# Scans over two columns of the state at once, with the initial state in a leading column, and GpSimd's product in two signalled halves

## The chip, the cores and the metric

The kernel runs on one core of a Trainium2 chip. The core has the engines PE (matmul), DVE (VectorE), ACT (ScalarE), POOL (GpSimd) and SP (SyncE, which here only issues DMAs). The metric is the time of one execution on the device in microseconds, the median of several runs.

## The reference

Eight batches of 256 tokens with 512 features go through an RWKV-like layer and then through a cross attention with 32 query heads and 8 key heads. The part that the change touches is the recurrence of the first layer, with 32 heads of size 16:

```
def step(s, rkvw):
    r_t, k_t, v_t, w_t = rkvw
    a = k_t[:, :, :, None] * v_t[:, :, None, :]
    out = jnp.einsum('bhk,bhkd->bhd', r_t, u * a + s)
    return (a + w_t[:, :, :, None] * s, out)
```

`w = exp(-exp(time_decay + tanh(x5_w @ decay_w1) @ decay_w2))`, and `s` begins as `s0`, taken from the context input. The output at a token uses the state before that token's own `k v`; the term with `u` (the bonus) is computed apart.

## The kernel before, in words

All weights stay in SBUF. Each engine runs a loop of passes; pass (b, a) does the first layer of batch b together with the attention of batch a = b - 1. The first pass has only b = 0, and the last only a = 7, so seven passes carry both. Data of the recurrence lie feature-major: 128 partitions are 8 heads x 16 k's, C = 4 chunks cover the 512 features, and T = 256 tokens lie along the columns.

**Ahead of the units (`before`).** PE, DVE, POOL and ACT make five mixed inputs one after the other and project them to v, k, decay, r and gate (`VS`, `KS`, `WS`, `RS`, `GS`). ACT copies v, k and r out of PSUM and makes the decay `wT` with two exponentials (lines 468 and 470). SP writes v to a scratch in DRAM and reads it back spread over the partitions into `AB`. DVE computes r u k (line 646) for the bonus; PE multiplies it by `hones` (line 919) and then finishes the gate's projection (line 829); ACT takes its tanh (line 478), and DVE finishes the gate (line 656).

**Units.** The 16 d's of a head are cut in groups of DH = 4: UNITS = 16 units of one chunk and four d's each. Per unit:

- SP loads the unit's v into `AB[:, u % 3]`, 512 KB (line 211), once unit u - 3 has been scanned.
- POOL multiplies it by k, 1024 columns, in place (line 376, signal `kv`).
- DVE copies the initial state into column 0 of four rows of `S[:, u % 2]` (line 665) and runs four scans of 255 columns, state = w * state + k v, each with its d's initial state as scalar operand (line 669).
- The rows are multiplied by r: in passes with an attention two d's by DVE (line 678) and two by POOL (line 384, signal `y_low`); in the first pass three by DVE and one by POOL (`DL`).
- PE sums over k with `pick` (line 938, `reduce`, signal `red`), which frees `S[:, u % 2]` for unit u + 2.

**Attention.** In step i of a pass DVE forms the maxima of four heads' scores out of PSUM (line 720, four instructions with an accumulator; one input in PSUM, the mask in SBUF; called a score group below), ACT the exponentials (488), PE the turns (960) and sums (980), ACT the copy between (495); every fourth step carries a division on DVE (730, 731).

**Order.** Each engine follows its own program, and semaphores join them. In step i DVE does the score group i, then `recurrence(b, i)` (from i = 2 on; units 0 and 1 are scanned ahead), then `times_r(b, i)`. POOL does k product u and then, for u of 1 and above, the product by r of unit u - 1. PE does scores i + 1, turns i, sums i, reduce i - 1. SP issues all DMAs in one order.

After the units of a pass, `wT` also holds the attention's keys in high and low part (lines 544, 545, 776) on the way to DRAM.

Of the kernel before, what the change touches and what calls it, by code (L numbers as in the profile page):

```python
# [6 lines left out]
F32R = mybir.dt.float32r  # L7
ALU = mybir.AluOpType
# [6 lines left out]
P = 128  # L15
# [9 lines left out]
DL = {True: 1, False: 2}  # L25
# [25 lines left out]
    w2_ps=10, x5m=5, x5=5, x5_high=1, proj_ps=5, hid=1, z_ps=1, proj=5, gate=1,  # L51
    ruk=1, bonus_ps=1, bonus=1, kv=UNITS, scan=2 * UNITS, y=UNITS, y_low=UNITS, red=UNITS, att=C,
# [9 lines left out]
def build(nc, d):  # L62

    ctx = ExitStack()
    with ctx:
# [31 lines left out]
        kT, vT, rT, wT = (sb(n, [P, C, T]) for n in ("kT", "vT", "rT", "wT"))  # L97
# [91 lines left out]
        def _(sp):  # L189
# [13 lines left out]
            def unit_in(b, u):  # L203

                c, q = divmod(u, NQ)
                if u >= NAB:
                    if past(b, "scan", 2 * (u - NAB + 1)):
                        sp.wait_ge(sem["scan"], count(b, "scan", 2 * (u - NAB + 1)))
                        alone()
# [5 lines left out]
            def body(b, a):  # L215
# [39 lines left out]
                if b is not None:  # L255
# [17 lines left out]
                if b is not None:  # L273
# [4 lines left out]
                    sp.wait_ge(sem["y_low"], count(b, "y_low", UNITS))  # L278
                    alone()
# [9 lines left out]
                    sp.dma_start(kscr.rearrange("a p t -> p a t"), wT[:, 1:3, :]).then_inc(sem["k_out"], 16)  # L289
# [23 lines left out]
        def _(pool):  # L313
# [30 lines left out]
            const(gp.memset(hid[:], 0.0))  # L344
            const(gp.memset(vaug[:], 1.0))
# [11 lines left out]
            def body(b, a):  # L357
                st.start()
                if b is not None:
# [9 lines left out]
                    dl = DL[a is None]  # L369
# [38 lines left out]
        def _(act):  # L408
# [20 lines left out]
            def before(b, a):  # L429
# [35 lines left out]
                if past(b, "k_out", 0):  # L465
                    act.wait_ge(sem["k_out"], count(b, "k_out", 0))
# [41 lines left out]
            def body(b, a):  # L508
# [22 lines left out]
                if b is not None:  # L531
# [12 lines left out]
                    st.then(sc.activation(wT[:, 0, :], ps[:, 2, 0:T], ACT.Identity, bias=vec[:, BK_COL:BK_COL + 1]))  # L544
                    sc.copy(wT[:, 1, :].bitcast(F32R), wT[:, 0, :]).then_inc(sem["k_hi"], 1)
# [12 lines left out]
        def _(dve):  # L558
# [57 lines left out]
            def before(b, a):  # L616
# [23 lines left out]
                dve.wait_ge(sem["s0_in"], count(b, "s0_in", 16))  # L640
                dve.wait_ge(sem["proj"], count(b, "proj", WS + 1))
                recurrence(b, 0, DL[a is None])

# [475 lines left out]
```

## Time and profile before

| | us |
|---|---|
| median of 3 runs | 1889.31 (1884.92 to 1893.89) |
| the profiled execution | 1892.48 |
| its span | 1890.7 |
| busy: PE / DVE / ACT / POOL | 1365.5 / 1255.0 / 605.7 / 683.4 |

Busy time counts an instruction from its recorded start to its recorded end, whatever it does in between. The profile's page also has a chain that ended last: 35% of it lies on DVE and 27% on PE, and 24% is issue, time in which the engine waited for nothing that the profile shows. The largest single groups are the scans of line 669, 512 instructions with 382.7 us, and POOL's product of line 376, 128 with 305.1 us.

### The profile page before, as it was taken

To read this page: it belongs to the slowest core of one execution; us is meant where nothing else is said; L and a number is where in the kernel's file an instruction comes from. 1 tells how busy PE (TensorE), PEld (TensorE's weight loads), DVE (VectorE), ACT (ScalarE), POOL (GpSimd) and SP (SyncE) were. 2 spreads that over 40 slices of the span, in tenths; PEclk is the share of its full clock that TensorE was granted. 3 is DMA by queue.
4 is the path that set the end of the run, shared out by engine and by line. 5 is a ranking of instruction groups with operands and counts; after the bars stand their busy time and mean duration, and the time that the engine had idled before them with its cause. 6 is when DMAs were issued, how large, how long until landed. Compare 5 with 4: busy or idle time off the path is not lost.

```text
span 1890.7 us, 21311 instructions
## 1 busy us (share of the span) xinstructions
PE 1365.5 (72%) x7040; PEld 869.1 (46%) x7040; DVE 1255.0 (66%) x2648; ACT 605.7 (32%) x1158; POOL 683.4 (36%) x384
## 2 busy tenths in 40 slices
PE   6525886688776886768866888668866688668475
PEld 5303563356544564335733455335643356334242
DVE  3797359853798449964499537984399744995042
ACT  2001224422344134432144223441234331443063
POOL 2561135421553234522355114541345213551101
PEclk9756998799878998799987998889987998879788
DMA  8232242225221262222522252212622216222400
GB/s 321 75 85 56 45 95 75 60 33 103 77 80 34 52 118 67 79 40 58 96 77 56 39 100 75 78 45 52 114 63 79 42 51 107 73 62 40 81 3 11
DMA packets 69313, 136.82 MB, mean 72 GB/s; under 512 B 7248, under 2 KB 46416, under 8 KB 67920
## 3 DMA queue, kind: packets, MB, share of 16 engines
q1 hardware_dynamic: 69200, 135.35, 31.0%
q8 instruction: 66, 1.08, 0.2%
q14 instruction: 47, 0.39, 0.1%
HBM read 116.46 MB, written 18.87 MB: 72 GB/s over the span
## 4 chain that ended last, share of the span: by engine, by line
DVE 35%; PE 27%; issue 24%; ACT 7%; POOL 6%; DMA 1%; DVEq 0%; POOLq 0%; SPq 0%; ACTq 0%
DVE S L669 11%; PE ps L829 9%; DVE S L665 8%; PE ps L836 7%; DVE xab L720 6%; DVE S L678 3%; PE ps L960 3%; PE ps L980 3%; POOL xab L367 3%; ACT PT L495 2%; ACT xab L488 2%; PE ps L919 2%; DVE tok L646 2%; PE ps L844 1%; POOL at_t L401 1%
## 5 line engine op out<-in xcount | busy, mean ns | idle before, releaser
L669 DVE TENSOR_TENSOR_SCAN S<-wT,s,AB 128x255 f32<-128x255 f32 x512 | 382.7, 806 | 22.8 <-POOL AB L376 22.8
L384 POOL TENSOR_TENSOR S<-S,rT 128x512 f32<-128x512 f32 (+1 forms) x128 | 199.5, 1559 | 414.2 <-DVE S L669 414.2
L488 ACT ACTIVATE xab<-xab,nmax 128x256 f32<-128x256 f32 x512 | 218.7, 499 | 369.2 <-DVE nmax L720 369.2
L376 POOL TENSOR_TENSOR AB<-AB,kT 128x1024 f32<-128x1024 f32 x128 | 305.1, 2386 | 0.0
L960 PE MATMUL ps<-ident,xab 128*128 128x128 f32 x1024 | 172.5, 323 | 133.8 <-ACT PT L495 132.9
L720 DVE CUSTOM_DVE_ANT_0 xab<-ps,sx_t 128x256 f32<-128x256 f32 x512 | 185.3, 416 | 52.5 <-PE ps L949 22.0
L938 PE MATMUL ps<-S,pick 128*32 128x256 f32 x1024 | 125.1, 489 | 129.2 <-POOL S L384 129.2
L960 PEld LDWEIGHTS ps<-ident,xab 128*128 128x128 f32 x1024 | 139.0, 167 | 162.0 <-ACT xab L488 112.4
L631 DVE SCALAR_TENSOR_TENSOR xab<-ps,vec,sx_t 128x256 f32<-128x256 f32 x160 | 66.3, 478 | 175.9 <-PE ps L881 175.9
L665 DVE COPY S<-s 128x4 f32<-128x4 f32 x128 | 180.7, 1412 | 1.5 <-PE ps L938 0.5
L980 PE MATMUL ps<-PT,vaug_t 128*32 128x256 f32 x1024 | 173.2, 469 | 8.2 <-ACT PT L495 5.9
L367 POOL TENSOR_TENSOR xab<-xab,xnT_t 128x1024 f32<-128x1024 f32 (+1 forms) x40 | 82.2, 2056 | 263.3 <-DVE xab L631 263.3
L495 ACT COPY PT<-ps 128x1024 f32<-128x1024 f32 x128 | 127.7, 998 | 63.9 <-PE ps L980 63.4
L352 POOL TENSOR_TENSOR rs<-ve,half 128x1 f32<-128x1 f32 (+1 forms) x40 | 27.2, 680 | 316.7 <-DVE ve L585 236.9
L938 PEld LDWEIGHTS ps<-S,pick 128*32 128x32 f32 x1024 | 33.2, 124 | 187.8 <-issue 125.7
L980 PEld LDWEIGHTS ps<-PT,vaug_t 128*32 128x32 f32 x1024 | 61.4, 127 | 73.9 <-issue 46.6
L829 PE MATMUL ps<-xab,WvT 128*128 128x256 f32 x256 | 70.8, 446 | 27.7 <-POOL xab L367 27.7
L678 DVE TENSOR_TENSOR S<-S,rT 128x512 f32<-128x512 f32 (+1 forms) x128 | 89.3, 698 | 0.0
L949 PE MATMUL ps<-K,Q 64*128 64x256 f32 x512 | 69.5, 358 | 26.3 <-issue 24.8
L811 DVE SCALAR_TENSOR_TENSOR rT<-rT,ps 128x512 f32<-128x512 f32 x16 | 11.0, 688 | 112.7 <-PE ps L836 112.7
L836 PE MATMUL ps<-Wo,xab 128*128 128x512 f32 x128 | 72.4, 720 | 17.9 <-ACT xab L530 17.9
L949 PEld LDWEIGHTS ps<-K,Q 64*128 64x128 f32 x512 | 43.0, 211 | 90.1 <-issue 75.1
(132 smaller groups left out, 2143.3 us busy)
## 6 DMA issues: line engine op xcount, KB each, us to landing
AB<-v_scratch SPq DMA_DIRECT2D x128, 512.0 KB
Q<-q_scratch SPq DMA_DIRECT2D x64, 256.0 KB, 10.0
K<-k_scratch SPq DMA_DIRECT2D x64, 128.0 KB, 5.5
x_in_t<-in_x SPq DMA_DIRECT2D x8, 512.0 KB, 3.4
v_scratch<-vT SPq DMA_DIRECT2D x32, 128.0 KB, 4.8
rT<-in_ctxT SPq DMA_DIRECT2D x8, 512.0 KB, 3.1
q_scratch<-kT SPq DMA_DIRECT2D x8, 512.0 KB, 3.0
q_scratch<-rT SPq DMA_DIRECT2D x8, 512.0 KB, 3.2
```

Of the source, the lines that this page charges most:

```text
L376: gp.tensor_tensor(ab, ab, kT[:, c:c + 1, :].to_broadcast([P, DH, T]), ALU.mult).then_inc(sem["kv"], 1)
L384: gp.tensor_tensor(state, state, rT[:, c:c + 1, :].to_broadcast([P, dl, T]), ALU.mult).then_inc(sem["y_low"], 1)
L488: ins = sc.activation(SM[:, (i + 1) % 2, h, :], SM[:, (i + 1) % 2, h, :], ACT.Exp, scale=-1.0, bias=nmax[:, i % 2, h:h + 1])
L495: sc.copy(PT[:], tm["D"]).then_inc(sem["pt"], 1)
L665: vv.tensor_copy(S[:, u % 2, :, 0], begin)
L669: ins = vv.tensor_tensor_scan(S[:, u % 2, k, 1:T], wT[:, c, 0:T - 1], AB[:, u % NAB, k, 0:T - 1], begin[:, k:k + 1], ALU.mult, ALU.add)
L720: ins = vv.tensor_tensor_reduce(out=SM[:, (i + 1) % 2, h, :], in0=sps, in1=mask[:, i // KVH, :], scale=-1.0, scalar=3.0e38, op0=ALU.add, o ...
L829: ins = mm(out[:, c, :], w[:, k, c * P:(c + 1) * P], x[:, k, :], start=(k == 0), stop=(k == C - 1))
L836: ins = mm(out[:, i, :], x[:, k, i * P:(i + 1) * P], w[:, k, :], start=(k == 0), stop=(k == C - 1))
L938: ins = mm(out[32 * k:32 * k + 32, :], pick[:, 24 - 8 * q:56 - 8 * q], S[:, u % 2, k, :], start=False, stop=(q == NQ - 1))
L960: ins = nc.tensor.transpose(ps[:, 6 + t, h * P:(h + 1) * P], SM[:, i % 2, h, t * P:(t + 1) * P], ident[:])
L980: ins = mm(ps[at_:at_ + 32, 5, side * T:side * T + T], vaug[:, t, kv, :], PT[:, t, h * T:h * T + T], start=(t == 0), stop=(t == 1))
```

## The change

- `vT` gets a leading column of zeros (`v1`, 257 columns per chunk), and SP writes columns 0 to 255 to the scratch, so that `AB` holds the v of the token before.
- The decay is kept twice in `w2[:, c, 0:2, :]`, shifted by a token, with a zero in column 0 of each copy. One scan over 512 columns then covers two d's: at each column 0 the zero decay drops what came before, and the initial state is added from `AB`.
- POOL multiplies by k in two halves of two d's, 2 x 255 columns each, copies the two initial states into column 0 (`tensor_copy`, 2 columns), and signals after each half. DVE's first scan waits for the first half alone. POOL waits for `s0_in`, which DVE did before.
- The copy of line 665, POOL's product by r and `y_low` are gone; DVE's `times_r` covers all four d's, 1024 columns, and waits for the unit's last scan.
- ACT makes the decay of each chunk with one exponential from PSUM and two from SBUF, 255 columns each, with a signal `w` per chunk, which DVE's first scan and PE's gate projection wait for.
- The attention's keys pass through `S[:, 0]` in place of `wT`; the wait for their write to DRAM moves from ACT to DVE's first scan of a pass.

```diff
-    ruk=1, bonus_ps=1, bonus=1, kv=UNITS, scan=2 * UNITS, y=UNITS, y_low=UNITS, red=UNITS, att=C,
+    ruk=1, bonus_ps=1, bonus=1, w=C, kv=2 * UNITS, scan=UNITS, y=UNITS, red=UNITS, att=C,
...
-        kT, vT, rT, wT = (sb(n, [P, C, T]) for n in ("kT", "vT", "rT", "wT"))
+        kT, rT = (sb(n, [P, C, T]) for n in ("kT", "rT"))
+        v1 = sb("vT", [P, C, T + 1])
+        vT = v1[:, :, 1:T + 1]
+        w2 = sb("wT", [P, C, 2, T])
...
-                                     vT[32 * k:32 * k + 32, :, :]).then_inc(sem["v_out"], 16)
+                                     v1[32 * k:32 * k + 32, :, 0:T]).then_inc(sem["v_out"], 16)
...
-                    sp.wait_ge(sem["y_low"], count(b, "y_low", UNITS))
-                    alone()
...
+            const(gp.memset(v1[:], 0.0))
+            const(gp.memset(w2[:], 0.0))
...
-                    for u in range(UNITS + 1):
-                        if u < UNITS:
-                            pool.wait_ge(sem[f"vb{u % NAB}_in"], count(b, f"vb{u % NAB}_in", 16 * (u // NAB + 1)))
-                            ab, c = AB[:, u % NAB, :, :], u // NQ
-                            gp.tensor_tensor(ab, ab, kT[:, c:c + 1, :].to_broadcast([P, DH, T]),
-                                             ALU.mult).then_inc(sem["kv"], 1)
-                        if u >= 1:
-
-                            if u == 1:
-                                pool.wait_ge(sem["proj"], count(b, "proj", RS + 1))
-                            pool.wait_ge(sem["scan"], count(b, "scan", 2 * u))
-                            state, c = S[:, (u - 1) % 2, 0:dl, :], (u - 1) // NQ
-                            gp.tensor_tensor(state, state, rT[:, c:c + 1, :].to_broadcast([P, dl, T]),
-                                             ALU.mult).then_inc(sem["y_low"], 1)
+                    pool.wait_ge(sem["s0_in"], count(b, "s0_in", 16))
+                    for u in range(UNITS):
+                        c, q = divmod(u, NQ)
+                        ab = AB[:, u % NAB, :, :]
+                        pool.wait_ge(sem[f"vb{u % NAB}_in"], count(b, f"vb{u % NAB}_in", 16 * (u // NAB + 1)))
+                        for k in range(0, DH, 2):
+                            gp.tensor_tensor(ab[:, k:k + 2, 1:T], ab[:, k:k + 2, 1:T],
+                                             kT[:, c:c + 1, 0:T - 1].to_broadcast([P, 2, T - 1]), ALU.mult)
+                            gp.tensor_copy(ab[:, k:k + 2, 0],
+                                           s0[:, c, q * DH + k:q * DH + k + 2]).then_inc(sem["kv"], 1)
...
                 for c in range(C):
-                    ins = sc.activation(wT[:, c, :], fm["A"][:, c, :], ACT.Exp, bias=vcol("time_decay", c))
-                st.then(ins)
-                sc.activation(wT[:], wT[:], ACT.Exp, scale=-1.0).then_inc(sem["proj"], 1)
+                    st.did(sc.activation(w2[:, c, 1, 1:T], fm["A"][:, c, 0:T - 1], ACT.Exp, bias=vcol("time_decay", c)))
+                for c in range(C):
+                    st.wait(but=C - 1 - c)
+                    sc.activation(w2[:, c, 0, 1:T], w2[:, c, 1, 1:T], ACT.Exp, scale=-1.0)
+                    sc.activation(w2[:, c, 1, 1:T], w2[:, c, 1, 1:T], ACT.Exp, scale=-1.0).then_inc(sem["w"], 1)
...
-                vv.tensor_copy(S[:, u % 2, :, 0], begin)
-                dve.wait_ge(sem["kv"], count(b, "kv", u + 1))
-                for part in (range(dl, DH), range(dl)):
-                    for k in part:
-                        ins = vv.tensor_tensor_scan(S[:, u % 2, k, 1:T], wT[:, c, 0:T - 1], AB[:, u % NAB, k, 0:T - 1],
-                                                    begin[:, k:k + 1], ALU.mult, ALU.add)
-                    ins.then_inc(sem["scan"], 1)
+                for k in range(0, DH, 2):
+                    dve.wait_ge(sem["kv"], count(b, "kv", 2 * u + k // 2 + 1))
+                    ins = vv.tensor_tensor_scan(S[:, u % 2, k:k + 2, :].rearrange("p d t -> p (d t)"),
+                                                w2[:, c, :, :].rearrange("p d t -> p (d t)"),
+                                                AB[:, u % NAB, k:k + 2, :].rearrange("p d t -> p (d t)"),
+                                                0.0, ALU.mult, ALU.add)
+                ins.then_inc(sem["scan"], 1)
...
-                dve.wait_ge(sem["scan"], count(b, "scan", 2 * u + 1))
-                state = S[:, u % 2, dl:DH, :]
-                vv.tensor_tensor(state, state, rT[:, c:c + 1, :].to_broadcast([P, DH - dl, T]),
+                dve.wait_ge(sem["scan"], count(b, "scan", u + 1))
+                state = S[:, u % 2, :, :]
+                vv.tensor_tensor(state, state, rT[:, c:c + 1, :].to_broadcast([P, DH, T]),
                                  ALU.mult).then_inc(sem["y"], 1)
...
-                pe.wait_ge(sem["y_low"], count(b, "y_low", u + 1))
```

## Rows read from the trace of the kernel before

**Rows 1.** The profile's page, its head: span and instructions.

```profile
span 1890.7 us, 21311 instructions
```

**Rows 2.** Windows: length, busy time by engine (instructions), PE clock, DMA share, GB/s.

```profile
946.25:1033.14 86.89, 57.58 (x408) 32.53 (x408) 86.82 (x196) 40.62 (x79) 48.90 (x26) 0.82 0.26 71
```

**Rows 3.** Timeline of DVE, one step: start us, us, line, operation, tiles.

```profile
959.50 0.41 DVE L720 CUSTOM_DVE_ANT_0 xab<-ps,sx_t 128x256 f32<-128x256 f32 x1
...
960.88 2.19 DVE L665 COPY S<-s 128x4 f32<-128x4 f32 x1
962.98 2.66 DVE L669 TENSOR_TENSOR_SCAN S<-wT,s,AB 128x255 f32<-128x255 f32 x4
965.55 0.66 DVE L678 TENSOR_TENSOR S<-S,rT 128x512 f32<-128x512 f32 x1
966.14 0.41 DVE L720 CUSTOM_DVE_ANT_0 xab<-ps,sx_t 128x256 f32<-128x256 f32 x1
```

**Rows 4.** Timeline of POOL, before and in the same step.

```profile
943.64 1.28 POOL L384 TENSOR_TENSOR S<-S,rT 128x512 f32<-128x512 f32 x1 [8.50 <-DVE S L669]
...
959.08 1.64 POOL L384 TENSOR_TENSOR S<-S,rT 128x512 f32<-128x512 f32 x1 [2.68 <-DVE S L669]
960.67 2.36 POOL L376 TENSOR_TENSOR AB<-AB,kT 128x1024 f32<-128x1024 f32 x1
```

**Rows 5.** Timelines of DVE at a pass's first unit.

```profile
926.41 2.83 DVE L669 TENSOR_TENSOR_SCAN S<-wT,s,AB 128x255 f32<-128x255 f32 x1 [2.31 <-POOL AB L376]
...
931.08 4.73 DVE L646 SCALAR_TENSOR_TENSOR tok<-rT,vec,kT 128x256 f32<-128x256 f32 x4
935.74 0.41 DVE L720 CUSTOM_DVE_ANT_0 xab<-ps,sx_t 128x256 f32<-128x256 f32 x1
```

**Rows 6.** DVE's groups in 946.25 to 1033.14: busy us, mean ns | idle before.

```profile
L669 DVE TENSOR_TENSOR_SCAN S<-wT,s,AB 128x255 f32<-128x255 f32 x52 | 34.6, 723 | 0.0
...
L720 DVE CUSTOM_DVE_ANT_0 xab<-ps,sx_t 128x256 f32<-128x256 f32 x56 | 20.3, 415 | 0.0
L678 DVE TENSOR_TENSOR S<-S,rT 128x512 f32<-128x512 f32 x14 | 9.3, 663 | 0.0
...
L731 DVE TENSOR_TENSOR at_t<-sx_t,rc 128x256 f32<-128x256 f32 x2 | 4.3, 2155 | 0.1
```

**Rows 7.** Timeline of POOL there: the k products of units 0 and 1.

```profile
924.03 4.66 POOL L376 TENSOR_TENSOR AB<-AB,kT 128x1024 f32<-128x1024 f32 x2
```

**Rows 8.** Timeline of DVE, one step of the first pass.

```profile
77.07 0.72 DVE L665 COPY S<-s 128x4 f32<-128x4 f32 x1
77.70 4.70 DVE L669 TENSOR_TENSOR_SCAN S<-wT,s,AB 128x255 f32<-128x255 f32 x4
82.33 0.93 DVE L678 TENSOR_TENSOR S<-S,rT 128x768 f32<-128x768 f32 x1
83.18 0.69 DVE L665 COPY S<-s 128x4 f32<-128x4 f32 x1
```

**Rows 9.** POOL's smallest instructions over the whole span, by shape.

```profile
L352 POOL TENSOR_TENSOR rs<-ve,half 128x1 f32<-128x1 f32 x32 | 21.6, 675 | 236.9 <-DVE ve L585 236.9
...
L325 POOL MEMSET half<- 128x2 f32 x1 | 0.1, 100 | 0.0
```

**Rows 10.** Windows: a stretch in which one `AB` load moves.

```profile
932.60:936.60 4.00, 0.73 (x2) 0.64 (x3) 4.00 (x8) 0.00 (x0) 2.54 (x2) 0.74 0.48 131
```

**Rows 11.** Timeline of PE: the bonus matmuls, and what they waited for.

```profile
935.87 3.78 PE L919 MATMUL ps<-tok,hones 128*128 128x256 f32 x8 [4.74 <-DVE tok L646]
```

**Rows 12.** Timeline of ACT: the decay's first exponentials, the copy of r.

```profile
919.11 1.57 ACT L468 ACTIVATE wT<-ps,vec 128x256 f32<-128x256 f32 x4 [2.08 <-PE ps L908]
...
927.27 1.01 ACT L474 COPY rT<-ps 128x1024 f32<-128x1024 f32 x1 [5.50 <-PE ps L829]
```

**Rows 13.** Timeline of PE at the start of the span.

```profile
8.26 1.97 PE L844 MATMUL ps<-ident,tok 128*128 128x128 f32 x8 [8.26 <-DMA mw<-in_mw]
```

**Rows 14.** Windows: a stretch inside 946.25 to 1033.14 with PE at half clock.

```profile
996.00:1009.60 13.60, 10.87 (x58) 6.64 (x58) 13.57 (x30) 6.74 (x14) 8.25 (x5) 0.50 0.29 80
```

More of the change, by code:

```diff
@@ L24 @@
 DH = 4
-DL = {True: 1, False: 2}
 NQ = HS // DH
@@ L50 @@
     var=2 * TT, rstd=2 * TT, xn=2 * TT, xT_ps=2, xnT=2 * C, xm=C, m1_ps=2, th=10,
-    w2_ps=10, x5m=5, x5=5, x5_high=1, proj_ps=5, hid=1, z_ps=1, proj=5, gate=1,
-    ruk=1, bonus_ps=1, bonus=1, kv=UNITS, scan=2 * UNITS, y=UNITS, y_low=UNITS, red=UNITS, att=C,
+    w2_ps=10, x5m=5, x5=5, x5_high=1, proj_ps=5, hid=1, z_ps=1, proj=4, gate=1,
+    ruk=1, bonus_ps=1, bonus=1, w=C, kv=2 * UNITS, scan=UNITS, y=UNITS, red=UNITS, att=C,
     att_ps=TT, cen=TT, sq=TT, gn_var=TT, gn_dev=TT, cenr=TT, aT_ps=1, aT=C, attg=1, wo_ps=TT, x1=1,
@@ L206, in unit_in @@
                 if u >= NAB:
-                    if past(b, "scan", 2 * (u - NAB + 1)):
-                        sp.wait_ge(sem["scan"], count(b, "scan", 2 * (u - NAB + 1)))
+                    if past(b, "scan", u - NAB + 1):
+                        sp.wait_ge(sem["scan"], count(b, "scan", u - NAB + 1))
                         alone()
@@ L288, in body @@
                         alone()
-                    sp.dma_start(kscr.rearrange("a p t -> p a t"), wT[:, 1:3, :]).then_inc(sem["k_out"], 16)
+                    sp.dma_start(kscr.rearrange("a p t -> p a t"), S[:, 0, 1:3, :]).then_inc(sem["k_out"], 16)
                     sp.wait_ge(sem["k_out"], count(b, "k_out", 16))
@@ L543, in body @@
                         act.wait_ge(s_w2, 16 * N_LATE)
-                    st.then(sc.activation(wT[:, 0, :], ps[:, 2, 0:T], ACT.Identity, bias=vec[:, BK_COL:BK_COL + 1]))
-                    sc.copy(wT[:, 1, :].bitcast(F32R), wT[:, 0, :]).then_inc(sem["k_hi"], 1)
+                    st.then(sc.activation(S[:, 0, 0, :], ps[:, 2, 0:T], ACT.Identity, bias=vec[:, BK_COL:BK_COL + 1]))
+                    sc.copy(S[:, 0, 1, :].bitcast(F32R), S[:, 0, 0, :]).then_inc(sem["k_hi"], 1)
                     shifted(b, 2, fm["A"], "ln2_w", "ln2_b", prev[:, :, 0:1])
@@ L639, in before @@
                                          ALU.add).then_inc(sem["x5_high"], 1)
-                dve.wait_ge(sem["s0_in"], count(b, "s0_in", 16))
-                dve.wait_ge(sem["proj"], count(b, "proj", WS + 1))
-                recurrence(b, 0, DL[a is None])
-                dve.wait_ge(sem["proj"], count(b, "proj", RS + 1))
+                dve.wait_ge(sem["w"], count(b, "w", C))
+                if past(b, "k_out", 0):
+                    dve.wait_ge(sem["k_out"], count(b, "k_out", 0))
+                recurrence(b, 0)
+                dve.wait_ge(sem["proj"], count(b, "proj", RS))
                 for c in range(C):
@@ L749, in body @@
                         if 2 <= i < UNITS:
-                            recurrence(b, i, DL[a is None])
+                            recurrence(b, i)
                         if i < UNITS:
-                            times_r(b, i, DL[a is None])
+                            times_r(b, i)
                         if i == 0:
@@ L775, in body @@
                     dve.wait_ge(sem["k_hi"], count(b, "k_hi", 1))
-                    vv.tensor_tensor(wT[:, 2, :].bitcast(F32R), wT[:, 0, :], wT[:, 1, :],
+                    vv.tensor_tensor(S[:, 0, 2, :].bitcast(F32R), S[:, 0, 0, :], S[:, 0, 1, :],
                                      ALU.subtract).then_inc(sem["k_lo"], 1)
@@ L898, in before @@
                         pe.wait_ge(sem["th"], count(b, "th", 10))
-                    if j >= 2:
+                    if j == GS:
+                        pe.wait_ge(sem["w"], count(b, "w", C))
+                    elif j >= 2:
                         pe.wait_ge(sem["proj"], count(b, "proj", j - 1))
@@ L993, in body @@
                         if b is not None and i == 0:
-                            pe.wait_ge(sem["proj"], count(b, "proj", RS + 1))
+                            pe.wait_ge(sem["proj"], count(b, "proj", RS))
                         scores(a, i + 1)
```

14 lines of the change are left out of this document (5 added, 9 removed).

## Prediction

> **What bounds the kernel now.** I read first the groups of instructions of one pass, then the timeline of VectorE and GpSimd side by side, and last what PE, ACT and the DMAs do in the same stretch. The span is 1890.7 us [rows 1]. In a pass that carries both a recurrence and an attention, seven of them in all, the stretch from the start of the second score group to that of the last is 86.89 us long, and VectorE is busy for 86.82 of it [rows 2]. The reader should not stop at that, because part of this busy time is waiting in disguise: the 4-column copy of line 665 is recorded from 960.88 until the scans begin at 962.98, 2.10 us [rows 3], and GpSimd's k product runs from 960.67 to 963.03 [rows 4]. The copy ends when GpSimd ends.
>
> The same happens to scans and multiplies. A scan that stood beside a running k product took 2.83 us [rows 5] instead of 723 ns [rows 6], and it ended just after that product did (924.03 + 4.66 = 928.69) [rows 7]. The division multiply of line 731 has 256 columns and a mean of 2155 ns, while 512 columns of line 678 take 663 ns [rows 6]. The score groups of line 720, with one operand in PSUM, keep 415 ns beside everything [rows 6]. So, as these rows show it, a VectorE instruction with both inputs in SBUF and a GpSimd product exclude each other, and whichever waits goes next: in the first pass a waiting product got in between the first and second scan, and four scans that alone take 2.57 us took from 77.70 to 82.33 [rows 8]. The product that had waited thus cost VectorE 2.06 us for 1024 columns.
>
> One step of VectorE [rows 3], 959.50 to 966.14, is: four score groups 1.38, the copy held by GpSimd 2.10, four scans 2.57, the multiply by r 0.59; sum 6.64. GpSimd fills the rest of the shared time, product by r and product by k from 959.08 to 963.03 [rows 4]. The two engines together have no gap, and this is what bounds the step.
>
> **The change part by part.**
>
> *Copy and GpSimd's product by r go.* The copy costs nothing of its own beyond the wait. GpSimd's product by r, 512 columns, 1.28 us uncontended [rows 4], becomes 512 more columns on VectorE. Line 678 advances 0.59 for 512 columns [rows 3] and 0.85 for 768 [rows 8], so 1.11 for 1024: 1.28 off one side, 0.52 on the other. That is 0.76 us of shared time less in each step, because VectorE is the quicker on the same columns.
>
> *Four scans become two.* Start to start a scan of 255 columns takes 0.643 [rows 3]. The trace has no other length. If nothing of it is fixed, 512 columns take 1.29; if columns cost what they cost the multiply (0.26 for 256), they take 0.91. The multiply's fixed part is under 0.1, so I go near the upper end: 1.2 each, 2.4 for two. The Trainium skill (DVE: opcode table, instruction layouts, handler registers and perf-mode slots, section 6) has this scan at half throughput; with the 0.96 GHz of its page VectorE: DVE Perf Modes that makes an estimate of 1.18, and a step shorter by 0.04.
>
> *The multiply now waits for the last scan.* Before, it needed the earlier pair alone. A scan is recorded 0.08 longer (723 ns [rows 6]) than its spacing, so 0.08 per unit. VectorE's own step is then 1.38 + 2.4 + 0.08 + 1.11 = 4.97.
>
> *GpSimd has two halves of 510 columns and two 2-column copies per unit.* A half that starts freely takes 1.21 (between the 1.28 of 512 columns, and half of the 2.36 of 1024 [rows 4]); one that waited costs VectorE half of 2.06, say 1.05. A 2-column GpSimd copy is not in the trace. From below: a 2-column memset, 100 ns; from above: the one-column power of line 352, 675 ns [rows 9]. The halves are plain products, whose times scale almost with their columns, so I take 0.1 to 0.15.
>
> *How they interleave.* A buffer is loaded after the unit three before it was scanned. The load moves data until about 936.6 after a scan that ended at 931.1 [rows 5, 10], some 5.5 us. A unit's second scan ends 1.5 after the half of its step, the load lands a step later inside the second scan, and GpSimd's first half gets in before the multiply: 1.05 for VectorE. The second half and a copy fall beside the score groups, which don't need the shared side: 1.21 + 0.15 of 1.38, hidden. The other copy costs about 0.05. If that cover were gone, the second half would cost 1.05 more. So a step takes 4.97 + 1.1 = 6.07 instead of 6.64.
>
> *Sum of the stretch.* The first interval has no scan: 1.38 + 1.11 = 2.5. Then 13 x 4.97 = 64.6, twelve units of GpSimd work (4 to 15) 12 x 1.1 = 13.2, and two divisions with their reciprocals at 0.6 (0.33 by the slope of line 678 up to the 2.16 recorded [rows 6]) 1.2: 81.5 for 86.89, 5.4 less.
>
> *The stretch before it.* Scans begin when half a product is there, 924.03 + 1.36 = 925.4. VectorE's own work up to the end of line 646 is 2.4 + 0.08 + 4 x 0.4, and GpSimd gets in with four halves and three copies, 4.5: 934.0, against some 935.8 now [rows 5, 11]. PE waits 4.74 us for exactly this [rows 11], so it moves with it. Bounds: five halves, 935.1; two, 931.9. I take 1.5 us.
>
> *ACT's decays.* Eight more exponentials of 255 columns at 0.4 end near 919.11 + 1.57 + 3.2 = 923.9, under GpSimd's first half (925.4); ACT stands idle for 5.50 us there anyway [rows 12]. Without that cover: 2.1 us per pass. The added waits in front of VectorE's first scan and PE's gate matmuls are met by then. GpSimd's wait for the initial state and the two memsets cost nothing that I can see: PE's first transposes wait until 8.26 for weights [rows 13]; the bound is 2 us, once. SP keeps its order, with fewer waits at the end of the loop.
>
> *Total.* 7 x (5.4 + 1.5) = 48. The first pass has no score groups, so both halves get in: 2.4 + 0.08 + 1.11 + 2.1 + 0.2 = 5.9 against 77.07 to 83.18, 6.11 [rows 8]; 13 x 0.2 + 1.5 = 4. Together 52. The profiled execution takes 1892.48, which gives 1840; the median 1889.31 is 3.2 under it: 1837.
>
> **Rivals.**
>
> 1. *GpSimd's tiny copies are dear* (the other side). With c for a copy, a step is 4.97 + 1.05 + c + (1.21 + c - 1.38): the second copy and half no longer fit beside the score groups. The stretch is even at c = 0.4 with the 1.5 gained ahead counted. At the 675 ns of line 352 [rows 9] the twelve units add 12 x 2.2 = 26.7 instead of 13.2; the gain of 6.9 turns into a loss of 6.6 a pass, and the gain ahead goes as well: 8 x 8 = 64, time 1953. For it: a 1-column power on the same engine does cost 675. Against it: other small instructions there cost 100.
>
> 2. *Attention keeps its pace.* In the stretch with PE at 0.50 of its clock, the 1.2 GHz level, PE was busy 10.87 of 13.60 us [rows 14], 5.3 a step. That is under 6.07, but if its waits add 1.3, the step stays where it is, and only the 1.5 ahead is won: 8 x 1.5 = 12, time 1877 to 1880.
>
> 3. *The scan is mostly fixed cost.* At 0.91 a scan, 13 x 0.58 = 7.5 more a pass: 1777.
>
> 4. *The change doesn't do what it says*: if a half-size signal gives nothing since GpSimd is a unit ahead anyway. That is so already in my sum, where only the first unit uses it; it gives no other time.
>
> **Chances.** The forecast 0.70, with a range of its own of 1810 to 1872: a scan of 1.29 adds 13 x 0.18 in eight passes, 19, and the worse bounds ahead of the stretch 8 x 0.9 and 2 at the start; a scan of 1.1 takes off 21, and the better bound ahead up to 6; dear copies 0.12; attention's pace, counted as no change, 0.10; cheap scans 0.08. A measurement of this kernel tells some 0.5% (9 us) from no change. Faster 0.78, same 0.10, slower 0.12. The range from 1793 to 1888 leaves out the dear copies and half of the cheap scans, and takes in what lies between.
>
> **What would show it.** Right: line 669 with 256 scans of 512 columns near 1.25 us recorded; no copy on VectorE in front of them; line 678 at 1.19; score groups 6.0 to 6.1 apart in the middle of a pass; GpSimd's halves alternately beside the score groups and between second scan and multiply. Wrong: GpSimd copies over 0.4 us; both halves of a unit between scans (steps over 7); scan over 1.3; VectorE idle before score groups, with PE named as releaser.

## The result, and the profile after

| | before | after |
|---|---|---|
| median | 1888.38 us (4 runs, 1884.92 to 1893.89) | 1818.3 us (4 runs, 1817.49 to 1821.09) |
| profiled execution | 1892.48 us | 1818.15 us |
| its span | 1890.7 us | 1816.4 us |

The ratio is 0.9629, 95% interval 0.9603 to 0.9655. The forecast was 1837 us, in a range of 1793 to 1888: 52 us less than the median before, where it became 70 less.

The first view is the windows of one stretch from the second score group of a pass to the last, as in [rows 2]; the columns are the same.

```profile
906.33:986.78 80.45, 54.88 (x408) 31.68 (x408) 79.93 (x158) 40.45 (x79) 48.22 (x48) 0.85 0.30 77
```

The stretch is 80.45 us long (80.17 in the mean over the seven passes, 86.90 before), and VectorE is still busy for all but half a microsecond of it. Its groups in the stretch, beside [rows 6]:

```profile
L664 DVE TENSOR_TENSOR_SCAN S<-wT,AB 128x512 f32<-128x512 f32 x26 | 40.8, 1609 | 0.0
L717 DVE CUSTOM_DVE_ANT_0 xab<-ps,sx_t 128x256 f32<-128x256 f32 x57 | 20.7, 419 | 0.0
L675 DVE TENSOR_TENSOR S<-S,rT 128x1024 f32<-128x1024 f32 x14 | 18.2, 1298 | 0.4
...
L728 DVE TENSOR_TENSOR at_t<-sx_t,rc 128x256 f32<-128x256 f32 x2 | 2.5, 1254 | 0.1
```

The mean of 1609 ns for a scan is not what a scan costs. VectorE's timeline tells the two cases apart, a scan pair that GpSimd interrupts and one that it does not (compare [rows 3]):

```profile
933.92 3.36 DVE L664 TENSOR_TENSOR_SCAN S<-wT,AB 128x512 f32<-128x512 f32 x2
937.31 1.23 DVE L675 TENSOR_TENSOR S<-S,rT 128x1024 f32<-128x1024 f32 x1
938.45 0.42 DVE L717 CUSTOM_DVE_ANT_0 xab<-ps,sx_t 128x256 f32<-128x256 f32 x1
...
940.11 1.32 DVE L728 TENSOR_TENSOR at_t<-sx_t,rc 128x256 f32<-128x256 f32 x1
941.36 2.33 DVE L664 TENSOR_TENSOR_SCAN S<-wT,AB 128x512 f32<-128x512 f32 x2
943.72 1.23 DVE L675 TENSOR_TENSOR S<-S,rT 128x1024 f32<-128x1024 f32 x1
```

GpSimd's timeline beside it (compare [rows 4]):

```profile
932.59 1.28 POOL L379 TENSOR_TENSOR AB<-AB,kT 128x510 f32<-128x510 f32 x1 [2.35 <-DMA AB<-v_scratch]
933.81 0.19 POOL L381 COPY AB<-s 128x2 f32<-128x2 f32 x1
933.95 2.24 POOL L379 TENSOR_TENSOR AB<-AB,kT 128x510 f32<-128x510 f32 x1
936.14 1.11 POOL L381 COPY AB<-s 128x2 f32<-128x2 f32 x1
938.53 1.27 POOL L379 TENSOR_TENSOR AB<-AB,kT 128x510 f32<-128x510 f32 x1 [1.28 <-DMA AB<-v_scratch]
```

One half, 932.59 to 933.87, lies beside the score groups. The second is issued at 933.95, waits for the first scan and gets in between the two: 3.36 instead of 2.33, so it costs VectorE 1.03. In the step with a division the second half begins earlier and holds the multiply of the division (1.32 recorded at 940.11), and the pair behind it takes 2.33; start to start a scan of 512 columns is then 1.13 to 1.14. An ordinary step is 5.93 us, one with a division 6.27 (6.64 and 6.97 before). GpSimd now stands idle until the load of `AB` lands: it waits for the DMA, no longer for VectorE's scan.

The first unit of the same pass, VectorE and then GpSimd (compare [rows 5, 7]):

```profile
888.69 4.54 DVE L664 TENSOR_TENSOR_SCAN S<-wT,AB 128x512 f32<-128x512 f32 x2 [3.64 <-POOL AB L381]
893.15 3.75 DVE L644 SCALAR_TENSOR_TENSOR tok<-rT,vec,kT 128x256 f32<-128x256 f32 x4
896.83 0.41 DVE L717 CUSTOM_DVE_ANT_0 xab<-ps,sx_t 128x256 f32<-128x256 f32 x1
```

```profile
887.26 1.26 POOL L379 TENSOR_TENSOR AB<-AB,kT 128x510 f32<-128x510 f32 x1
888.47 0.18 POOL L381 COPY AB<-s 128x2 f32<-128x2 f32 x1
```

From the start of the k product to the first score group it is 9.57 us, where it was 11.71 (924.03 to 935.74). From there to the second score group it is 9.3 in the mean, before 10.5. Windows of this part, one pass before and two after:

```profile
935.74:946.25 10.51, 9.84 (x40) 7.80 (x40) 7.06 (x17) 2.74 (x5) 2.61 (x2) 0.73 0.09 27
...
896.83:906.32 9.49, 8.83 (x40) 7.01 (x40) 7.65 (x14) 2.73 (x5) 6.00 (x6) 0.82 0.14 39
1111.67:1119.72 8.05, 6.18 (x37) 5.01 (x35) 8.05 (x13) 2.73 (x5) 6.99 (x7) 1.00 0.15 38
```

VectorE has work for only 7 to 8 us here. In the pass at 896.83 it ends by waiting for the gate (ACT's tanh, which comes behind PE's bonus and gate matmuls):

```profile
904.13 1.02 ACT L475 ACTIVATE g<-ps 128x1024 f32<-128x1024 f32 x1 [4.11 <-PE ps L826]
...
905.19 1.22 DVE L654 SCALAR_TENSOR_TENSOR g<-g,ps 128x1024 f32<-128x1024 f32 x1 [1.31 <-ACT g L475]
```

So the length of this part goes with PE's granted clock: 0.73 to 0.75 before, 0.82 in six passes after, 1.00 in the one of 8.05. (1.00 is the upper of its two levels, 2.4 GHz; a mean below that is mixed with the lower one, 1.2 GHz.)

VectorE in the first pass (compare [rows 8]), where a step is 5.55 and was mostly 6.2:

```profile
74.67 3.40 DVE L664 TENSOR_TENSOR_SCAN S<-wT,AB 128x512 f32<-128x512 f32 x2
78.11 2.10 DVE L675 TENSOR_TENSOR S<-S,rT 128x1024 f32<-128x1024 f32 x1
80.14 3.35 DVE L664 TENSOR_TENSOR_SCAN S<-wT,AB 128x512 f32<-128x512 f32 x2
```

**Where the time came from.** By the starts of the score groups, the first pass with an attention begins 11.9 us earlier (258.61 for 270.54) and the last pass 75.2 earlier (1722.95 for 1798.11). The seven passes between hold 7 x 6.7 = 47 from the stretches, 7 x 1.2 = 8 from the first to the second score group (the part whose length goes with PE's clock), and 8 from the rest, from the last score group of a pass to the first of the next, which went from 124.4 to 123.3 in the mean. That last part is uneven. Windows of it in two successive passes:

```profile
348.43:473.38 124.95, 104.95 (x436) 69.00 (x432) 58.75 (x115) 33.36 (x67) 32.10 (x25) 0.90 0.38 71
563.20:684.64 121.44, 100.66 (x436) 66.38 (x432) 58.78 (x116) 33.36 (x67) 32.11 (x25) 0.94 0.39 73
```

With all but the same busy time on VectorE, ACT and GpSimd it takes 3.5 us more where the granted clock of PE is 0.90 instead of 0.94. The end of the kernel behind the last score group does the same work in 41.4 us at a mean granted clock of 0.71, and in 36.2 at 0.87 in the run with the multiply by r alone. Differences of some 10 us between kernels with the same steps lie in these parts, and why the clock differs was not found; so the experiments below are read by their steps and stretches first.

### The profile page after: what moved, and what is told of

The parts are those of the page before. It is cut to its first block, busy times and chain, and to the rows that moved or that the text cites. A ratio compares the mean times of both kernels' runs of the same rounds, so it can differ in the third digit from the quotient of the medians.

```text
span 1816.4 us, 21144 instructions
## 1 busy us (share of the span) xinstructions
PE 1347.1 (74%) x7040; PEld 856.7 (47%) x7040; DVE 1180.7 (65%) x2264; ACT 615.0 (34%) x1214; POOL 709.1 (39%) x642
## 4 chain that ended last, share of the span: by engine, by line
DVE 32%; issue 27%; PE 26%; ACT 6%; POOL 6%; DMA 1%; DVEq 1%; POOLq 0%; SPq 0%; ACTq 0%
DVE S L664 17%; PE ps L833 8%; PE ps L826 8%; DVE xab L717 8%; POOL xab L369 3%; PE ps L978 2%; PE ps L958 2%; ACT PT L492 2%; PE ps L841 1%; ACT xab L485 1%; DVE tok L644 1%; PE ps L918 1%; POOL at_t L398 1%; POOL AB L379 1%; ACT xab L535 1%
## 5 line engine op out<-in xcount | busy, mean ns | idle before, releaser
L379 POOL TENSOR_TENSOR AB<-AB,kT 128x510 f32<-128x510 f32 x256 | 373.1, 1458 | 244.1 <-DMA AB<-v_scratch 244.0
L664 DVE TENSOR_TENSOR_SCAN S<-wT,AB 128x512 f32<-128x512 f32 x256 | 402.9, 1611 | 29.6 <-POOL AB L381 29.3
L675 DVE TENSOR_TENSOR S<-S,rT 128x1024 f32<-128x1024 f32 x128 | 176.8, 1381 | 3.8
L381 POOL COPY AB<-s 128x2 f32<-128x2 f32 x256 | 171.0, 668 | 0.0
L386 POOL TENSOR_TENSOR at_t<-res,rows 128x1024 f32<-128x1024 f32 x8 | 18.8, 2350 | 232.5 <-PE ps L841 232.5
L833 PE MATMUL ps<-Wo,xab 128*128 128x512 f32 x128 | 79.3, 777 | 17.6 <-ACT xab L527 17.6
L947 PEld LDWEIGHTS ps<-K,Q 64*128 64x128 f32 x512 | 41.4, 202 | 93.0 <-issue 56.3
```

Source lines behind the costliest of these rows:

```text
L379: gp.tensor_tensor(ab[:, k:k + 2, 1:T], ab[:, k:k + 2, 1:T], kT[:, c:c + 1, 0:T - 1].to_broadcast([P, 2, T - 1]), ALU.mult)
L381: gp.tensor_copy(ab[:, k:k + 2, 0], s0[:, c, q * DH + k:q * DH + k + 2]).then_inc(sem["kv"], 1)
L664: ins = vv.tensor_tensor_scan(S[:, u % 2, k:k + 2, :].rearrange("p d t -> p (d t)"), w2[:, c, :, :].rearrange("p d t -> p (d t)"), AB[:, u ...
L675: vv.tensor_tensor(state, state, rT[:, c:c + 1, :].to_broadcast([P, DH, T]), ALU.mult).then_inc(sem["y"], 1)
L833: ins = mm(out[:, i, :], x[:, k, i * P:(i + 1) * P], w[:, k, :], start=(k == 0), stop=(k == C - 1))
```

## The experiments

All times are medians of four runs (of five for the multiply by r back on GpSimd); ratios are to the kernel before, which was timed again with each group of experiments, 1888 to 1893 us. The score groups' starts give the steps. Eight of the twelve times lie outside the range that their theory gave; only the single signal, the multiply by r with halves, the shared product without its wait, and the one with the first pass changed lie inside.

**GpSimd's product whole** (the change without its halves).

```diff
-                        for k in range(0, DH, 2):
-                            gp.tensor_tensor(ab[:, k:k + 2, 1:T], ...)
-                            gp.tensor_copy(ab[:, k:k + 2, 0], ...).then_inc(sem["kv"], 1)
+                        gp.tensor_tensor(ab[:, :, 1:T], ...)
+                        gp.tensor_copy(ab[:, :, 0], s0[:, c, q * DH:q * DH + DH]).then_inc(sem["kv"], 1)
```

> The k product of a unit in one piece of 1020 columns again, with one signal; all else as in the changed kernel. Theory (VectorE's two-input instructions and GpSimd's products exclude each other, and the halves pay because one of them fits beside the 1.38 us of score groups): a whole product takes about 2.35 us, so it either costs VectorE 2.06 between two instructions or starts beside the score groups and holds the next scan back by about 1; steps of 5.9 and 6.9 take turns, mean 6.4 to 6.6 instead of 5.93, and the time is 1860 to 1877 us. In the first pass, which has no score groups, the step stays near 5.5. Rival (the halves help only by their early signal, at the first unit of a pass): 1.2 us a pass, 1828 us.

1815.4 us, 0.9617 (0.9576 to 0.9659): no loss at all. The timelines show two cycles, that is two orders in which a step can repeat itself: a dear one with steps of about 7, and a cheap one of 5.67. VectorE and GpSimd where the product arrives during the scans:

```profile
492.20 2.33 DVE L662 TENSOR_TENSOR_SCAN S<-wT,AB 128x512 f32<-128x512 f32 x2
494.57 3.42 DVE L673 TENSOR_TENSOR S<-S,rT 128x1024 f32<-128x1024 f32 x1
497.91 0.41 DVE L715 CUSTOM_DVE_ANT_0 xab<-ps,sx_t 128x256 f32<-128x256 f32 x1
```

```profile
494.56 2.34 POOL L378 TENSOR_TENSOR AB<-AB,kT 128x1020 f32<-128x1020 f32 x1 [3.61 <-DMA AB<-v_scratch]
...
549.46 2.59 POOL L378 TENSOR_TENSOR AB<-AB,kT 128x1020 f32<-128x1020 f32 x1 [3.08 <-DMA AB<-v_scratch]
```

```profile
551.13 3.12 DVE L662 TENSOR_TENSOR_SCAN S<-wT,AB 128x512 f32<-128x512 f32 x2
```

At 494.56 it gets in ahead of the multiply, which is recorded with 3.42 instead of 1.23: a step of about 7. At 549.46 it arrives during the multiply, begins at its end, has 1.38 beside the score groups and holds the next scans by the rest (3.12 for 2.33): a step of 5.67. One pass stayed for a while in the first cycle (stretch 85.4); the six others were 78.0 to 79.4. My expectation had only cycles with a dear step in them, and no pass that stays at 5.67.

**Both halves under one signal.**

```diff
-                            gp.tensor_copy(...).then_inc(sem["kv"], 1)
+                            ins = gp.tensor_copy(...)
+                        ins.then_inc(sem["kv"], 1)
```

> The changed kernel with both halves of GpSimd's product, but one signal after the second. Theory: VectorE's first scan of a pass waits in any case until the second half is done, because GpSimd starts that half before the scan can go; later units are ready a step ahead. No change: 1814 to 1822 us. Rival (the early signal lets the first scan begin a half earlier): 1.2 us in each of 8 passes, 1828 us.

1819.4 us, 0.9614 (0.9582 to 0.9646), steps 5.93: the separate signal is worth nothing that can be measured.

**Four scans of 256 columns**, with the leading column.

```diff
-                    ins = vv.tensor_tensor_scan(S[:, u % 2, k:k + 2, :].rearrange("p d t -> p (d t)"),
...
+                    for d in (k, k + 1):
+                        ins = vv.tensor_tensor_scan(S[:, u % 2, d, :], w2[:, c, 0, :], AB[:, u % NAB, d, :],
+                                                    0.0, ALU.mult, ALU.add)
```

> Four scans of 256 columns per unit again, with the leading zero of the decay and a constant 0 as initial value; all else as in the changed kernel. Theory: a scan has a fixed part. If the columns alone made the 0.643 us of a 255-column scan differ from the 1.13 of a 512-column one, four take 2.57 against 2.27, 0.3 more in each of 128 units: 1858 us. If part of the 0.643 came from the initial value as an operand, four take about 2.4 and the time is 1835. Rival (scans have no fixed part worth naming, merging them brings nothing): 1818 us.

1817.3 us, 0.963 (0.9594 to 0.9666). The step is 6.03 instead of 5.93 and the stretch 81.4 in the mean instead of 80.2; that is 9 us. The time does not show them, because the parts between took 121.9 instead of 123.3 and the end behind the last score group 37.7 instead of 41.4, at a higher granted clock of PE (0.84 for 0.71 in the end). The time alone would have spoken for the rival. VectorE's four scans with nothing in between:

```profile
943.01 2.42 DVE L665 TENSOR_TENSOR_SCAN S<-wT,AB 128x256 f32<-128x256 f32 x4
945.47 1.23 DVE L674 TENSOR_TENSOR S<-S,rT 128x1024 f32<-128x1024 f32 x1
```

They are 0.58 apart with a constant as initial value, against 0.643 for 255 columns with an operand [rows 3]. Four took 2.66 before; now 2.42, and two merged ones 2.33.

**The multiply by r of two d's back on GpSimd.**

```diff
+                            gp.tensor_tensor(state, state, rT[:, c:c + 1, :].to_broadcast([P, 2, T]),
+                                             ALU.mult).then_inc(sem["y_low"], 1)
-                state = S[:, u % 2, :, :]
+                state = S[:, u % 2, 2:DH, :]
```

> The product by r of two of the four d's back on GpSimd, as before the change; merged scans and halves stay. Theory: VectorE saves 0.55 us per unit, GpSimd gets 1.15 to 1.28 on the same shared side, so a step grows from 5.93 to 6.2 or 6.4, and the first pass by 0.6 a step: 1850 to 1870 us. Rival (VectorE's own work is the bound and GpSimd has room): 0.55 less in each of 128 units, 1750 to 1765 us.

1844.4 us, 0.9763 (0.9728 to 0.9798), steps 6.18 to 6.31, stretch 82.8: 26 us of the gain are gone. In the profiled execution, which took 1853.6, 18 us lie in the stretches and 10 in the first pass.

**The multiply by r alone** (the kernel before, with only this part of the change and the signals that belong to it).

```diff
-DL = {True: 1, False: 2}
+DL = {True: 0, False: 0}
-                            gp.tensor_tensor(state, state, rT[:, c:c + 1, :].to_broadcast([P, dl, T]),
-                                             ALU.mult).then_inc(sem["y_low"], 1)
```

> The kernel before with one part of the change alone: VectorE multiplies all four d's by r, GpSimd only by k, in one piece; four scans of 255 columns with the initial state as operand and the 4-column copy stay. Theory (what counts is the time for which VectorE and GpSimd keep each other out, and the product by r is cheaper on VectorE): the step is the 5.67 us of the run with a whole product, plus 0.10 for four scans in place of two, plus some 0.2 for the operand, plus 0.06 for the copy: 6.0 to 6.1 against 6.64, so 1825 to 1845 us. Rival (the gain needs the merged scans and the leading column): 1880 to 1890 us.

1863.9 us, 0.986 (0.9832 to 0.9888): 24.5 us, less than the theory's 43 to 63. The same two cycles are here, steps of 6.08 and 7.26, and four of the seven passes were in the dear one for three to five steps (stretches of 83.0, and of 86.3 to 89.1). VectorE's multiply in the one and its copy in the other:

```profile
722.67 3.20 DVE L668 TENSOR_TENSOR S<-S,rT 128x1024 f32<-128x1024 f32 x1
...
1182.67 0.96 DVE L655 COPY S<-s 128x4 f32<-128x4 f32 x1
```

**The multiply by r alone, and GpSimd's product in halves.**

```diff
-                            gp.tensor_tensor(ab, ab, ...).then_inc(sem["kv"], 1)
+                            for k in range(0, DH, 2):
+                                gp.tensor_tensor(ab[:, k:k + 2, :], ...).then_inc(sem["kv"], 1)
```

> The kernel before with the whole multiply by r on VectorE and GpSimd's product in two halves of 512 columns, each with its signal; no leading column, four scans with their operand, VectorE's copy stays. Theory (halves make the step even, one beside the score groups and one getting in ahead of the multiply, and the leading column with the merged scans brings the rest): step 1.38 + 0.07 + 2.57 + 0.08 + 1.11 + 1.03 = 6.24, none at 7.26, stretch 84 to 85 in all seven passes, time 1848 to 1860, so that 30 to 40 us of the change's 70 are left for the leading column and the merged scans. Rival (without the leading column the halves bring what they bring with it, nothing): 1861 to 1868. Other rival (multiply by r and halves are all of it): 1815 to 1830.

1854.2 us, 0.9807 (0.9772 to 0.9843). The steps are 6.22 with a few of 7.1 to 7.7, each soon followed by one of 5.3, and no pass stays in the dear cycle: all seven stretches are 84.0 to 84.4, against 85.7 in the mean of the run before this. The two intervals overlap a little, so the 10 us rest on the stretches (7 x 1.6 = 11) as much as on the times. From here to the whole change it is 36 us.

**Every 2-column copy done three times**, the added ones into a tile that nobody reads.

```diff
+                            for again in range(2):
+                                gp.tensor_copy(junk[:, u, k // 2, again, :], s0[:, c, q * DH + k:q * DH + k + 2])
```

> The changed kernel; each of GpSimd's 2-column copies is followed by the same copy twice more into spare columns, four more a unit. Theory: a copy takes 0.18 us when GpSimd is free, and passes while VectorE hands over from one instruction to the next; what it costs is the room beside the score groups, 0.3 us a pair, so at most 0.3 to 0.6 a step in twelve steps: 1820 to 1860 us. Rival (copies are dear, 0.4 us or more of VectorE's time each): 4 x 0.4 x 128 = 205 more, over 2000 us. Other rival: nothing at all, 1818.

1805.8 us, 0.9562 (0.9538 to 0.9585): 512 more copies, and faster. GpSimd's timeline:

```profile
527.63 1.23 POOL L383 COPY junk<-s 128x2 f32<-128x2 f32 x2
528.80 0.19 POOL L384 COPY AB<-s 128x2 f32<-128x2 f32 x1
```

Alone a copy takes 0.19; held by a scan it is recorded with 1.1 to 1.2. Against the change the last pass begins 11 us earlier: 7 x 0.2 less in the stretches, 7 x 0.75 less from the first to the second score group, where in four passes it takes 7.8 at a granted clock of 1.00 instead of 9.5 at 0.82; 1.4 less in each of the six parts between; and 3.6 more in the first pass. There the price of the copies does show: a step of 6.02 instead of 5.55, 0.12 for each of the four added, and VectorE now waits 0.25 in each step for GpSimd's signal. It shows in the passes with an attention too: four steps with one division take 24.7 instead of 24.1. In the stretches that is paid back by the second and the fourth step, where the halves fall otherwise. The rest of what is paid back lies where the length goes with PE's clock. GpSimd's halves lie alike beside the first score group in a pass with 9.5 and in one with 7.8, and PE stood idle for 2.0 us ahead of its bonus matmuls in both; so what the copies have to do with the clock is not shown.

**VectorE takes half of the k product**, 510 of 1020 columns, and GpSimd begins its own when the multiply by r of the unit two before has ended.

```diff
+                        if u >= NAB:
+                            pool.wait_ge(sem["y"], count(b, "y", u - 1))
+                        gp.tensor_tensor(ab[:, 0:2, 1:T], ...)
+                        gp.tensor_copy(ab[:, :, 0], ...).then_inc(sem["kv"], 1)
...
+                high = AB[:, u % NAB, 2:DH, 1:T]
+                vv.tensor_tensor(high, high, kT[:, c:c + 1, 0:T - 1].to_broadcast([P, DH - 2, T - 1]),
+                                 ALU.mult).then_inc(sem["kd"], 1)
```

> GpSimd multiplies only d's 0 and 1 by k, and starts unit u's half once VectorE has finished the product by r of unit u - 2, so beside the score groups; VectorE multiplies d's 2 and 3 itself, 510 columns. Theory: the half that got between VectorE's instructions cost 1.03 us, VectorE does the same columns in 0.57; a step is 1.38 + 0.57 + 2.27 + 0.08 + 1.13 = 5.4 instead of 5.93, the first pass's 5.1 instead of 5.55; the time is 1760 to 1775 us. Rival (GpSimd's products run for nothing beside the scans, VectorE is the bound by its own instructions): 0.57 more in each of 128 units, 1885 to 1890 us.

1749.7 us, 0.9261 (0.9227 to 0.9294), faster than both kernels and than the range of the theory. VectorE, one step, and GpSimd beside it:

```profile
906.38 0.42 DVE L723 CUSTOM_DVE_ANT_0 xab<-ps,sx_t 128x256 f32<-128x256 f32 x1
...
907.75 0.69 DVE L664 TENSOR_TENSOR AB<-AB,kT 128x510 f32<-128x510 f32 x1
908.35 2.33 DVE L670 TENSOR_TENSOR_SCAN S<-wT,AB 128x512 f32<-128x512 f32 x2
910.72 1.23 DVE L681 TENSOR_TENSOR S<-S,rT 128x1024 f32<-128x1024 f32 x1
911.86 0.42 DVE L723 CUSTOM_DVE_ANT_0 xab<-ps,sx_t 128x256 f32<-128x256 f32 x1
```

```profile
906.54 1.27 POOL L380 TENSOR_TENSOR AB<-AB,kT 128x510 f32<-128x510 f32 x1 [4.14 <-DVE S L681]
```

GpSimd's half lies wholly beside the score groups, and 0.60 for VectorE's own half takes the place of the 1.03 of the half that got in: 5.48 for the step. Of the 65 us between the two profiled executions 32 lie in the stretches and 7 in the first pass. The rest lies in the parts whose length goes with PE's clock; from the first to the second score group it is 1.00 (0.98 in one pass) instead of 0.82, and VectorE is busy for nearly all of the 7.7 us.

**The same without the added wait.**

```diff
-                        if u >= NAB:
-                            pool.wait_ge(sem["y"], count(b, "y", u - 1))
```

> The kernel with the product shared between GpSimd and VectorE, without the wait that holds GpSimd's half back until VectorE has finished a product by r. Theory: the half then starts when its load lands, 5.6 us after the scans of the unit three before. Two cycles are possible: the load lands in the product by r and the half falls beside the score groups (step 5.5, time 1750, the wait does nothing), or it lands in a scan and costs 1.03 (step 6.4 to 6.5, time near 1830). By the order at the start of a pass I take the first for most steps: 1748 to 1790. Rival (the place of GpSimd's half doesn't matter): 1750 exactly as with the wait, at any landing.

1756.8 us, 0.9297 (0.9272 to 0.9322), steps 5.49: the load lands so that the half falls beside the score groups by itself. What the wait gains lies mostly between the first and second score group (8.6 without, 7.7 with).

**The shared product with its wait, and the first pass on VectorE alone**, GpSimd only copying there (the cut shows what changes against the run with the shared product).

```diff
-                        if u >= NAB:
+                        if u >= NAB and a is not None:
...
-                high = AB[:, u % NAB, 2:DH, 1:T]
+                high = AB[:, u % NAB, low:DH, 1:T]
```

> The kernel in which VectorE multiplies two of the four d's by k itself, with the first pass changed: there VectorE multiplies all four and GpSimd only copies the initial states. Theory: with no score groups to lie beside, GpSimd's 510 columns cost the first pass 1.05 us a unit and VectorE's 0.53; a step falls from 5.17 to 4.65, 15 units give 7 us, time 1740 to 1746. Rival (in the first pass the loads of AB or PE's sums set the step instead): 1748 to 1753.

1743.3 us, 0.9218 (0.9179 to 0.9258), the lowest median, with an interval that overlaps that of the shared product; the step of the first pass is 4.83 instead of 5.17 (4.65 expected), and the first pass with an attention begins 4.8 us earlier.

**The whole product, begun by a signal.**

```diff
+                        if u >= NAB:
+                            pool.wait_ge(sem["y"], count(b, "y", u - 1))
                         gp.tensor_tensor(ab[:, :, 1:T], ...)
```

> One product of 1020 columns per unit, one copy of 4 columns and one signal, as in the run with the whole product, but from unit 3 on GpSimd begins it only when VectorE has ended the multiply by r of the unit two before. Theory (the place of the product decides, not its division into halves): the product always begins beside the score groups, 1.38 us of its 2.36 are hidden there, and it holds the next scan for about 0.9; every step is 5.67, none is 6.9 to 7.05, the stretch is 78 to 79.4 in all seven passes, and the time is 1806 to 1814. Rival (halves are worth something of their own): steps stay at 5.9 or more, 1818 to 1840.

1824.7 us, 0.965 (0.9617 to 0.9682): a miss. The steps are even, but 5.89 and not 5.67. GpSimd's product and VectorE's scans:

```profile
912.81 2.35 POOL L380 TENSOR_TENSOR AB<-AB,kT 128x1020 f32<-128x1020 f32 x1 [12.35 <-DVE S L675]
```

```profile
912.64 0.42 DVE L717 CUSTOM_DVE_ANT_0 xab<-ps,sx_t 128x256 f32<-128x256 f32 x1
...
914.02 3.34 DVE L664 TENSOR_TENSOR_SCAN S<-wT,AB 128x512 f32<-128x512 f32 x2
```

The product begins 0.17 after the score groups, where one that had already been issued begins with them. All of that is paid by the scans behind: 3.34, where they took 3.12 in the cheap cycle.

**The multiply by r alone, begun by that signal.**

```diff
+                            if u >= NAB:
+                                pool.wait_ge(sem["y"], count(b, "y", u - 1))
                             gp.tensor_tensor(ab, ab, ...)
```

> The kernel before with the whole multiply by r on VectorE (as in the run with that part alone), and GpSimd's product begun only when the multiply by r of the unit two before has ended. Theory: what that run lost against its forecast lies in the stretches whose steps were 7.26, where the product got in between the last scan and the multiply. With the product beside the score groups every step is 6.08 (6.42 with a division), the stretch 83.0 in all seven passes; the four longer stretches of that run give back 3.3 + 4.7 + 5.1 + 6.1 = 19, and the time is 1840 to 1852. Rival (the move of the multiply is worth no more than 25 us wherever the product falls): 1858 to 1870.

1869.3 us, 0.9891 (0.9862 to 0.992): a miss for the same reason. No step is 7.26 any more, but all are 6.30 instead of 6.08 (6.37 in the first of the seven passes). The stretch is 85.1, and 86.0 in that first one, where 83.0 was forecast: 16 of the 19 us are lost again. The remaining 3 do not show in the time. In the profiled executions the last pass begins 5 us earlier than with the multiply by r alone, and the end behind the last score group takes 5 us longer, at a granted clock of 0.70 for 0.87.

## Why the prediction was right, and where its sizes were off

**The bound.** Right: a VectorE instruction with both inputs in SBUF and a GpSimd product exclude each other, and the order in which they get their turn sets the step. The Trainium skill (SBUF — State Buffer, Who interferes with whom) has the shared port pair as an exclusive lock, which these runs agree with: two scans take 2.33 us, and 3.36 with one half of GpSimd's product between them. What they add is who comes next: a GpSimd product that waits gets in between two VectorE instructions that follow each other without a gap. VectorE's 4-column copy of before, with one input, was held as well (2.10 us in [rows 3]). The Trainium skill (Perfetto Trace Analysis, Optimizing Scalar/DVE Operations) says that moving work between these two engines might not help; here moving it to GpSimd costs, 26 us for 512 columns a unit, and taking it back pays.

**The step**, 6.07 forecast, 5.93 measured; the stretch was to lose 5.4 and lost 6.7. Score groups 1.38 and multiply 1.11 to 1.14 held. The scan was 1.134 and not 1.2: 0.13 for two. The term was nearly all columns, as argued, but the price per instruction that I read from 255 columns contained 0.06 that a scan with a constant as initial value doesn't have. One half got in per unit at 1.03 (1.05 forecast), one lay beside the score groups. It got in between the scans and not ahead of the multiply, and it was the second half and not the first: the order forecast was wrong, and the sum held because either half costs the same in either place. A division cost 0.34, the lower bound given.

**The copies** are hardly to be seen, where I had 0.05 in the step and 0.2 in the first pass: two scans, the multiply with its wait and two halves, 2.27 + 0.10 + 1.14 + 2.06 = 5.57, fill the 5.55 of that pass. At 0.12 for an added one (in the first pass, where GpSimd then sets the step) they are far from the 0.4 at which the first rival (dear copies) began. Their mean of 668 ns in the trace is time held by a scan.

**The first pass** is the term that was most off: 4 forecast, 11.9 measured up to its end. Its step was to be 5.9 and is 5.55 (0.13 from the scans, the 0.2 of copies), and I compared it with a single step of 6.11, where 6.2 was the rule. From the scans of unit 0 to those of unit 15 it is 89.0 us, before 99.3: 10.3 less, of which the first interval alone, up to unit 1's scans, has 2.0. Another 0.3 lies ahead of the units and 1.3 behind them.

**Ahead of the stretch**, 1.5 taken where the steps gave 1.8; measured 2.1 up to the first score group. The 1.2 that follow, from the first to the second score group, I had not costed at all; unit 1's scans lie there, but its end is set by the gate, and so by PE, whose granted clock rose there from 0.73 to 0.82. What in the change raised it, if anything, no run shows. On the other side about 1 us a pass was given back between the passes, at a lower clock of PE in some of them.

**The rivals.** Attention does not set the pace: VectorE is busy for 79.93 of 80.45, and its score groups there wait for nothing (0.0 idle before line 717). The scan is not mostly fixed cost. That the separate signal gives nothing was in the sum already and held.

**What each part is worth.** Taken in this order: the multiply by r 24.5 us, the halves then 10, the leading column with all that hangs on it 36. The times hold the parts that go with PE's clock; by the seven stretches alone the three are 8, 11 and 28 of 47 us. The multiply by r has only 8 there because four passes fell into the dear cycle: at the 83.0 of the others it would be 27. By the steps, the leading column is worth 6.22 - 5.93 = 0.29 a unit, 37 for 128 units: 0.19 down to the step with four scans and the leading column (6.03), somewhat less than those four scans themselves save (2.66 to 2.42 recorded), and 0.10 for merging them. VectorE's copy was free there as well, since it only waited for GpSimd. In the order reversed the halves are worth nothing (1815.4 without them): with the leading column the whole product happened to fall into its cheap cycle in six passes of seven. The halves buy an even step and not a shorter one. Why a pass stays in the one or the other cycle was not settled beyond this: what starts GpSimd is the load of `AB`, and where in VectorE's step that lands decides.

## What to carry to other kernels

When two engines exclude each other, count a step as the sum of the locked work of both, less what fits beside work that needs no lock. Then give the locked work to the engine that does it in less time, and leave the other only what the unlocked stretch covers; here that gave another 69 us, some 39 of them in the stretches and the first pass. A mean duration in such a trace contains waits, so prices come from start-to-start distances in places where the other engine stands idle.

## What was not expected of the hardware

- A scan whose initial value is an operand took some 0.06 us more than one with a constant: 0.643 for 255 columns against 0.58 for 256; 512 columns take 1.134. The two kinds also differ in the column at which their output begins (1 and 0), so that the operand is the cause is likely and not shown.
- A GpSimd product that waits at the lock begins as soon as it is free (steps of 5.67); one released by a semaphore at that same moment begins about 0.2 us later (912.81 for 912.64), and in a tight cycle that is lost in every step (5.89).
- With 512 added instructions of 0.19 us on GpSimd the kernel took 12 us less (1805.8 for 1818.3). Most of that lies in parts whose length goes with PE's granted clock: from the first to the second score group, 7.8 us at 1.00 and 9.5 at 0.82 with the same work. A change of 10 us in the time of such a kernel thus says little of the change itself, even where its runs agree within 6 us.
